# Layer 0 of a four-layer network: the query half of the first stack is loaded before the last two part stores, and two maxima stand ahead of the last splits

### What does this kernel compute?

```python
x = L0_attn_x
xn = _layernorm(x, axis=-1)
x = x + _L0_attn_ref(xn, ..., L0_attn_J_attn, L0_attn_lambda_attn) + _L0_ffn_ref(xn, ...)
xn = _layernorm(x, axis=-1)
x = x + _L1_attn_ref(...) + _L1_ffn_ref(...)
xn = _layernorm(x, axis=-1)
x = x + _L2_attn_ref(...) + _L2_ffn_ref(...)
xn = _layernorm(x, axis=-1)
x = x + _L3_attn_ref(...) + _L3_ffn_ref(...)
```

### What does the change do?

On DVE, the last two maxima of the fourth group and the split of that group's maxima stand ahead of the copies and splits of KN0 and KN1, no longer behind them. On the SP queue, only the first six part stores are issued before the query half of stack 0; then come the last two stores (KN0, KN1), the wait for their landing, and the key half of stack 0. PE's and ACT's order is the same.

```diff
             maxima(3, 12, 14)
             for i in range(2, 6):
                 low(i)
+            maxima(3, 14, 16)
             if front:
                 for i in range(6, 8):
                     dve.wait_ge(*high_ready.at(l, it, i - 3))
...
                     nc.vector.tensor_copy(split0(i)[:, 0, :].bitcast(F32R), raw0(l, i)).then_inc(kn_high.sem, 1)
                 low(6)
                 low(7)
-            maxima(3, 14, 16)
             if back:
                 if front:
                     dve.wait_ge(*parts_stored[3].at(l, it, 32))
...
-            def stack(g):
+            def stack(g, sides=(0, 1)):
                 if back:
                     sp.wait_ge(*st.filled(l, it, ("E", g, TT - 1, 1)))
-                for side, tile in enumerate((q_a, k_a)):
+                for side in sides:
+                    tile = (q_a, k_a)[side]
                     sp_stack(sp, l, it, g, side, tile[:, g, :, :], 2 * DIM, 2 * HD, slice(GH * g, GH * g + GH))
+
+            def store(i):
+                side, part, m = WHERE0[SPLITS0[i]]
+                at = part * DIM + m * P
+                sp.wait_ge(*split.at(l, it, i + 1))
+                dst = parts_dram[side, 0:4 * DIM, :].rearrange("(a f) n -> f a n", a=2)
+                sp.dma_start(dst[at:at + P, :, :], split0(i)).then_inc(parts_stored[SLOT0[i]].sem, 16)
+
+            def stored(slot):
+                sp.wait_ge(*parts_stored[slot].at(l, it, 32))
+                fence(sp)
...
-                for i, name in enumerate(SPLITS0):
-                    side, part, m = WHERE0[name]
-                    at = part * DIM + m * P
-                    sp.wait_ge(*split.at(l, it, i + 1))
-                    dst = parts_dram[side, 0:4 * DIM, :].rearrange("(a f) n -> f a n", a=2)
-                    sp.dma_start(dst[at:at + P, :, :], split0(i)).then_inc(parts_stored[SLOT0[i]].sem, 16)
-            if front:
-                for i in range(4):
-                    sp.wait_ge(*parts_stored[i].at(l, it, 16 * SLOT0.count(i)))
-                    fence(sp)
-                stack(0)
+                for i in range(6):
+                    store(i)
+                for slot in range(2):
+                    stored(slot)
+                stack(0, (0,))
+                for i in range(6, 8):
+                    store(i)
+                for slot in range(2, 4):
+                    stored(slot)
+                stack(0, (1,))
                 if not back:
                     sp.wait_ge(*stack_ready(l, it, 0))
                     fence(sp)
```

### Where does the old version spend its time?

How to read it: one execution, slowest core, us unless ns; L and a number is a source line. 1 busy time by engine, 2 the same in 40 slices (tenths; PEclk the granted TensorE clock), 3 DMA queues, 4 the chain that set the end, 5 groups by cost and what they waited for, 6 DMA issues and landing times.

```text
span 3269.9 us, 49877 instructions
## 1 busy us (share of the span) xinstructions
PE 3021.9 (92%) x14086; PEld 1835.7 (56%) x14087; DVE 1859.0 (57%) x4528; ACT 1338.7 (41%) x1921; POOL 312.7 (10%) x349
## 2 busy tenths in 40 slices
PE   5999999999989999999989999999997788998998
PEld 3455545554545555555545555556664466666666
DVE  5656565566547777777637767752223554444552
ACT  1544454345425555555533334323232333333333
POOL 0000000000000000000011111121112211111110
PEclk7999999999879999999989999999998799999999
DMA  6432553255131122222241111112222433333340
GB/s 206 142 107 77 162 149 104 72 161 149 45 81 49 52 58 61 55 61 55 73 177 32 51 39 38 45 58 75 81 78 66 111 68 90 91 91 86 84 89 18
DMA packets 136009, 276.61 MB, mean 85 GB/s; under 512 B 20208, under 2 KB 77936, under 8 KB 124496
## 3 DMA queue, kind: packets, MB, share of 16 engines
q1 hardware_dynamic: 122896, 241.75, 26.4%
q0 software_dynamic: 10464, 28.59, 3.0%
q10 hardware_dynamic: 2592, 5.58, 0.6%
HBM read 176.16 MB, written 99.68 MB: 84 GB/s over the span
## 4 chain that ended last, share of the span: by engine, by line
PE 76%; DVE 9%; issue 5%; DMA 4%; ACT 4%; SPq 1%; another core or an unknown queue 1%; POOL 0%; DVEq 0%; ACTq 0%; POOLq 0%
PE bank L483 7%; PE bank_u L545 6%; PE pair L529 6%; PE pair L585 5%; PE bank L506 5%; PE pair L686 4%; PE pair L1903 3%; PE bank_m L483 3%; PE pair L2728 3%; PE bank_m L2692 3%; PE pair L730 3%; DVE nmax L856 2%; PE pair L2343 2%; PE bank L2692 2%; PE pair L494 2%
## 5 line engine op out<-in xcount | busy, mean ns | idle before, releaser
L762 ACT ACTIVATE probs<-pair 128x1024 f32<-128x1024 f32 x512 | 504.2, 1022 | 257.6 <-PE pair L529 253.8
L856 DVE TENSOR_REDUCE nmax<-bank 128x1 f32<-128x512 f32 x664 | 441.3, 685 | 210.9 <-PE bank L506 207.7
L856 DVE TENSOR_REDUCE nmax<-bank_m 128x1 f32<-128x512 f32 x360 | 246.4, 684 | 85.4 <-PE bank_m L506 79.8
L545 PE MATMUL bank_u<-probs,vext 128*32 128x512 f32 x2048 | 283.2, 626 | 0.3 <-ACT uraw L749 0.3
L506 PE MATMUL bank<-k_a,q_a 96*128 96x512 f32 x336 | 173.5, 551 | 22.9 <-DMA k_a<-parts_dram 19.6
L529 PE MATMUL pair<-q_a,k_a 98*128 98x512 f32 x512 | 172.4, 443 | 17.1 <-ACT probs L762 11.8
L529 PE MATMUL pair<-q,k 98*128 98x512 f32 x512 | 167.3, 410 | 2.9 <-DVEq L1528 2.2
L1938 ACT ACTIVATE probs<-pair 128x896 f32<-128x896 f32 x128 | 115.6, 917 | 123.5 <-PE pair L1825 80.5
L506 PE MATMUL bank<-k,q 96*128 96x512 f32 x328 | 149.7, 490 | 17.0 <-DMA k<-parts_dram 9.7
L2028 DVE CUSTOM_DVE_ANT_0 bank<-bank,mask_q 128x128 f32<-128x128 f32 (+1 forms) x320 | 118.6, 417 | 78.2 <-PE bank L1807 67.4
L529 PEld LDWEIGHTS pair<-q_a,k_a 98*128 98x128 f32 x512 | 89.0, 198 | 112.5 <-ACT probs L762 65.6
(11 more groups left out here) (380 smaller groups left out, 5847.8 us busy)
## 6 DMA issues: line engine op xcount, KB each, us to landing
parts_dram<-parts SPq DMA_DIRECT2D x64, 512.0 KB, 2.8
q_a<-parts_dram SPq DMA_DIRECT2D x32, 512.0 KB, 5.2
k_a<-parts_dram SPq DMA_DIRECT2D x32, 512.0 KB, 7.2
q<-parts_dram SPq DMA_DIRECT2D x64, 256.0 KB, 3.7
xs<-xres SPq DMA_DIRECT2D x24, 512.0 KB, 3.0
xl<-xs SPq DMA_DIRECT2D x24, 512.0 KB, 4.1
x_in<-xg SPq DMA_DIRECT2D x74, 128.0 KB, 2.1
yg_dram<-y_out POOLq DMA_DIRECT2D x72, 128.0 KB, 2.0
```

What stands on the lines that cost most here:

```text
L545: ins = nc.tensor.matmul(bank_u[32 * h:32 * h + 32, :], vext[:, kt, kv(g, h), :], probs[:, kt % 2, h * SEQ:(h + 1) * SEQ], start=(kt == 0) ...
L762: nc.scalar.activation(probs[:, kt % 2, hp * 2 * SEQ:hp * 2 * SEQ + n], st.tile(l, name)[:, 0:n], ACT.Exp).then_inc(st.free["act"].sem, 1)
L856: nc.vector.tensor_reduce(nmax[:, g % 2, qt, h:h + 1], sc.tile(l, name)[:], AX, ALU.max, negate=True).then_inc(sc.free["dve"].sem, 1)
```

### What were the times without the change?

| | |
|---|---|
| time, median of 3 runs | 3272.52 us (3272.26 to 3273.16) |
| profiled execution | 3271.63 us, span 3269.9 us, mean granted clock 0.959 |
| PE busy | 3021.9 us (92% of the span) |
| DVE busy | 1859.0 us (57%) |
| ACT busy | 1338.7 us (41%) |
| chain that ended last | PE 76%, DVE 9%, issue 5%, DMA 4%, ACT 4% |
| PE before L506, waiting for k_a from parts_dram, 0 to 820 us | 19.6 us in 5 waits, the longest 17.5 us |
| PE before L515, waiting for DVE's split of the maxima (L864), 0 to 820 us | 9.6 us in 8 waits, the longest 1.4 us |

### What did the forecast say?

The prediction took PE to set the pace where the change acts, with later keys stalling it. It took +1.7 us for each of seven passes and +1 us in PRE0, +13 us: 3284 us, range 3262 to 3297.

### What happened to the run time?

New time over old: 1.0096, so slower.

The changed kernel took 3305.64 us (median of 9 runs, 3297.61 to 3309.63) against 3272.68 us for the kernel before (10 runs, 3267.26 to 3283.04): ratio 1.0096, 95% interval 1.0084 to 1.0109. That is 33 us slower. The profiled execution took 3307.15 us, span 3305.4 us.

The account below looks back on a forecast made before the run.

Parts of the forecast that it names:

- the price of a pass: Each of seven MAIN0 passes: taken as 1.7 us longer, from PE's later start on stack 0 and a low clock.
- What delays the keys: SP queue, MAIN0: KN stores queue behind the query load's bytes; key half issued about 345.5, landing near 350.6 to 351.
- PE gains at the maxima's split: MAIN0, fourth group: PE's 1.17 us wait for DVE goes, gaining 1.2 us and up to about 2 us of slow clock.
- How late PE starts: First scores of stack 0, MAIN0: PE, 3 us early, stalls and starts about 0.5 to 1 us later than before.
- The slack of about 1 us: First scores of stack 0: PE can win only about 1 us before it waits for keys landing near 349.
- The low clock behind the stall: MAIN0, behind PE's wait for the keys: a low clock probably follows, costing another 1 to 2 us a pass.
- PRE0: In PRE0, the same extra trip through DRAM costs +1 us.
- The other side: MAIN0: KN stores overlap the query load, keys land near 348.5, PE keeps about 1.6 us a pass; 3261 us.

### Why the prediction had the direction right and the size wrong

I forecast 3284 us (range 3262 to 3297), slower by 11 to 12 us; it was 3305.6, slower by 33 us and outside the range. The step that failed is the price of a pass, 1.7 us, and in it above all how much later PE starts on stack 0: 0.5 to 1 us forecast, 2.3 us measured.

**The main cause.** PE needs the key half of the first stack, and the change makes it land later while it brings PE there earlier. In each of seven passes PE reaches the first scores of stack 0 3 us earlier than before, stands idle for 5.6 us (before 0.3), starts 2.3 us later than before, and then runs for 4 to 7 us at a granted clock near 0.50, which makes the rest of the pass 2.4 us longer. The pass went from 108.2 to 113.0 us. The kernel before had a slow stretch too, behind its wait for DVE's maxima; the change took that away and put one behind the stall. Set against each other, PE's idle time is 4.2 us of the 4.8 and the slower clock 0.6 us. With the query and key bytes of stack 0 all but taken away, and everything else of the change kept, the wait is gone, the pass is 105.7 us and the kernel is faster than before (ratio 0.9927), where the changed kernel has 113.5 us and 1.0087 on the same chip: the loss hangs on the landing of the stack.

**What delays the keys.** The key loads are issued 12.8 us after the J stores, before 7.9. KN1, the last part store, is issued 3.0 us later than before: with DVE's order alone it is 1.5 us late, and with the queue's order alone already the whole 3.0, since it then waits for the first stores' landing and the query issue. And the last two part stores stand behind the query load in one queue. Their landing, from KN1's issue to the key issue, took 7.0 us; with the query load reduced to two rows, its waits and order kept, 3.6 us; with the stores issued ahead of the whole query load 3.8 us, and the kernel was back at the time of before (0.9993). The Trainium skill, "DMA: Bandwidth & Descriptors", section "Queues, rings and completion order", says that on each DMA engine descriptors are consumed in ring order; the 7.0 against 3.6 us agree. The prediction had this mechanism.

**That PE gains at the maxima's split: right.** The wait of 1.17 us at the transposes went away, the low clock behind it moved, and PE came 3 us earlier. That gain is real, as the run with hardly any bytes of stack 0 shows: its start is 3.5 us earlier than before. In the changed kernel all of it was waited away.

**How late PE starts: right in sign, too small.** The step said 0.5 to 1 us later than before; it was 2.3. Three terms were off. The key loads were issued 12.8 us after the J stores where I had 11.6 (345.5 less 333.90). A key half alone took 5.4 us in the mean (5.9 in the pass shown) from issue to PE's start where I put 5.1, the landing of a leading query half; the load of stack 1 is issued right behind it here, and whether that is the reason wasn't tried. And I read PE's start of before from one pass, 16.4 us after J; the mean of seven is 16.0. The slack of about 1 us that I gave PE there came from the same pass: in four of the seven passes of before PE already waited 0.2 to 1.2 us for the keys.

**The low clock behind the stall: right that it comes, too small in size.** I gave it 1 to 2 us a pass, as probable; it came in all seven passes and cost 2.4. The low clock that I took to go with the wait at the split, up to about 2 us, went: PE came 3 us earlier, and only 1.2 us of that is the wait. Where no low clock follows the start, the rest of a pass takes 73.0 us both in the kernel before and in the passes of the runs with a short wait. The Trainium skill, "TensorE: Matmul & The Clock Gate", section "HAM oscillation — how this bites in real kernels", describes waits for DMA ahead of each tile of work that put the clock down each time, so that the next tile starts slow; the trace agrees, with 0.53 in the 6 us behind the wait of the pass shown and 1.00 in the 6 us after those.

**PRE0: right in sign, too small.** I had +1 us; PE starts the first scores of stack 0 48.59 us into the span instead of 46.12, of which 0.5 us was there already at the J stores, and the first pass of MAIN0 opens 3.3 us later than before (102.73 against 99.39).

**The sum.** My two terms, 0.5 to 1 us and 1 to 2 us, add up to 1.5 to 3 us a pass, and I took 1.7, near the lower end, without saying why; 4.8 was measured, all of it in these two terms, so even the upper ends fall short. Seven passes and PRE0 make 37 us by the traces up to the end of MAIN0, where I had 13. My 3284 us is also 1.5 us less than that sum gives from 3272.5.

**The other side.** The forecast gave 3261 us if the stores overlapped the query load. They didn't: 7.0 us from KN1's issue to the key issue, where stores issued ahead of the query load took 3.8. With the stores issued first the key half was early enough for PE to start 1.1 us sooner than in the kernel before, and even then the time stayed level, because a wait of 2.3 us a pass was left, with the low clock behind it in most passes.

**What I held at first and had to give up.** After the result I thought that the DVE part alone would be harmless. Alone it lost 0.64%: it delays the KN stores by 1.5 us and brings PE 3 us earlier, so PE stalls for 4.5 us and the low clock comes with that. The queue part alone makes a stall too, of 2.9 us in the mean (1.6 to 4.5), with the low clock behind six of seven, and it keeps the wait at the maxima's split. With both parts PE stands for 5.6 us, no sum of the two stalls. I read from this why the two losses (0.64% and 0.71%) don't add up; no run tests that reading.

**What stays open.** The stretch ahead of J takes 19.1 or 20.5 us in different passes of the same kernel, more often 20.5 in the run with the DVE order alone (six of seven), where the granted clock is below 1.00 at the border of two passes: at the longer border of the kernel before it is 0.58 and 0.57 in two windows of 2 us, at the one ahead of it 1.00 in both. In the run with the DVE order alone this is 1.0 us of the mean pass, so its loss is not the stall's alone. The changed kernel has 20.5 us in two of seven passes on the first chip and in three on the second, the kernel before in one of seven. What sets it wasn't tried. Nor was the part of the low clock in the loss isolated by a run of its own: it is read from passes with and without it.

### What carries over to other kernels?

Before a load is put ahead of stores in the same queue, count its bytes into the landing of those stores and of all that waits for them; issue the stores first and let the load fill their round trip. A wait taken away from the engine that sets the pace is worth only the slack at its next wait: look up when the next operand lands, and whether the change also moves that. And price a stall at more than its idle time where PE is full behind it: here 5.6 us of idle time brought a slow stretch with it that cost 2.4 us, and ate up what the change had won by removing the other one.

### What did the runs show of the hardware that I had not expected?

Waits of nearly the same length had or had not a low clock behind them. In the seven passes of the run with the KN stores first, waits of 1.9 to 2.8 us were followed by a low clock five times; one of 1.88 us and one of 2.20 us weren't, one of 1.92 us was. Without the query bytes, waits of 0.9 to 1.4 us never had one. The wait of 1.1 to 1.2 us in the kernel before, ahead of which PE was busy for 5.35 to 5.37 of 6.00 us, was followed by a fall of the granted clock to 0.50 in all seven passes. Ahead of the waits of the two other runs PE was busy for the whole 6.00 us. What PE does ahead of a short wait seems to count beside the wait; that is a reading of these passes, not a test. It can't be all: ahead of the seven waits with the KN stores first PE was equally full, and two had no low clock behind them; and at the border of two passes in the kernel before PE was busy for 2.98 of 4.00 us once and for 2.97 another time, with 1.00 behind the first and 0.58 behind the second. What decides there stays open.
